# One transformer layer with 4-bit weights: attention's weighted sum in two halves of the array, and a dequantisation of five passes and a clamp

**Profiler page.** The page is one execution under the profiler, slowest core; times in us unless marked ns, Lnnn a source line. Parts: engine busy times, 40 slices in busy tenths (PEclk is TensorE's granted clock), DMA queues, the critical chain, the costliest instruction groups (busy, mean ns, idle before and its releaser), DMA issues.

```text
span 203.3 us, 2322 instructions; the slowest of 8 cores (201.0 to 203.3 us)
## 1 busy us (share of the span) xinstructions
PE 184.0 (91%) x876; PEld 134.4 (66%) x876; DVE 111.3 (55%) x148; ACT 148.5 (73%) x145; POOL 17.4 (9%) x30
## 2 busy tenths in 40 slices
PE   7849999998639999999959999999999999999970
PEld 7538878743418888885648866677666777667720
DVE  7973677985950353754995073525525370716054
ACT  3022869939946899989998999999999999980000
POOL 8940000000040000000030000000000000000011
PEclk9988999999856999999997888888888888888887
DMA  4999999400299999583087828794877516000002
GB/s 102 235 290 319 318 189 189 119 6 0 75 270 177 196 197 210 125 175 134 0 155 176 197 94 172 157 271 42 224 152 224 126 31 155 0 3 2 0 0 103
DMA packets 7963, 28.50 MB, mean 140 GB/s; under 512 B 1104, under 2 KB 3216, under 8 KB 7696
## 3 DMA queue, kind: packets, MB, share of 16 engines
q1 hardware_dynamic: 7824, 28.32, 58.7%
q10 hardware_dynamic: 128, 0.03, 0.1%
HBM read 27.79 MB, written 0.52 MB: 139 GB/s over the span
## 4 chain that ended last, share of the span: by engine, by line
PE 68%; ACT 17%; DVE 7%; issue 4%; ACTq 3%; POOLq 0%; POOL 0%
PE ps_s L569 29%; PE ps_o L733 14%; PE ps_o L679 9%; ACT aside L107 7%; PE ps_x L586 6%; DVE place L516 5%; ACT w_rest L107 4%; ACT w_first L107 4%; PE ps_o L602 3%; PE ps_s L626 3%; ACTq L392 3%; PE ps_s L630 3%; DVE place L509 1%; PE ps_x L626 1%; PE ps_x L630 1%
## 5 line engine op out<-in xcount | busy, mean ns | idle before, releaser
L107 ACT ACTIVATE w_rest<-w_rest 128x1536 f32<-128x1536 f32 (+1 forms) x33 | 48.7, 1475 | 0.0
L569 PE MATMUL ps_s<-xt,w_rest 128*128 128x256 f32 x176 | 48.1, 436 | 0.0
L569 PEld LDWEIGHTS ps_s<-xt,w_rest 128*128 128x128 f32 x176 | 39.2, 222 | 12.8 <-issue 6.7
L107 ACT ACTIVATE aside<-aside 128x1536 f32<-128x1536 f32 x28 | 41.3, 1473 | 0.0
L553 DVE TENSOR_TENSOR hid<-ps_s,silu_g 128x256 f32<-128x256 f32 x14 | 5.9, 425 | 41.4 <-PE ps_s L569 41.4
L679 PE MATMUL ps_o<-pt,v 128*128 128x128 f32 (+1 forms) x128 | 24.9, 342 | 2.2 <-ACT pt L412 2.2
L115 DVE SCALAR_TENSOR_TENSOR w_rest<-aside,w_rest 128x1536 f32<-128x1536 f32 x11 | 19.3, 1754 | 12.0 <-ACT w_rest L107 12.0
L733 PE MATMUL ps_o<-w_rest,hid 128*128 128x512 f32 x44 | 24.8, 699 | 0.0
L679 PEld LDWEIGHTS ps_o<-pt,v 128*128 128x128 f32 x128 | 21.7, 202 | 4.8 <-ACT pt L412 2.7
L120 DVE SCALAR_TENSOR_TENSOR w_rest<-w_rest,scales 128x1536 f32<-128x1536 f32 x11 | 19.3, 1758 | 0.4
L107 ACT ACTIVATE aside<-w_rest 128x1536 f32<-128x1536 int32 x11 | 16.2, 1473 | 1.8 <-DMA w_rest<-q_codes 1.8
(11 more groups left out here) (76 smaller groups left out, 230.8 us busy)
## 6 DMA issues: line engine op xcount, KB each, us to landing
scales<-absmax SPq DMA_DIRECT2D x28, 384.0 KB, 6.7
w_rest<-q_codes SPq DMA_DIRECT2D x11, 768.0 KB, 8.2
w_first<-q_codes SPq DMA_DIRECT2D x3, 768.0 KB, 17.9
wv<-w_t SPq DMA_DIRECT2D x1, 1024.0 KB, 14.2
wo<-w_t SPq DMA_DIRECT2D x1, 1024.0 KB, 23.4
wq<-w_t SPq DMA_DIRECT2D x1, 768.0 KB, 8.5
wk<-w_t SPq DMA_DIRECT2D x1, 768.0 KB, 10.9
x_in<-x_t SPq DMA_DIRECT2D x2, 256.0 KB, 3.8
```

What stands on the lines that cost most here:

```text
L107: self.nc.scalar.activation(to, source, ACT.Prelu, bias=bias, scale=scale, alpha=slope).then_inc(self.bent[chain], 1)
L569: done = nc.tensor.matmul(out, left, right, start=n == 0, stop=n == len(parts) - 1)
```

**Old kernel.**

| what | value |
|---|---|
| time, median of 3 runs | 205.61 us (205.52 to 205.7) |
| the profiled execution: its own time, its span | 205.08 us, 203.3 us |
| mean granted TensorE clock, slowest core | 0.873 |
| busy PE, PEld, DVE, ACT, POOL | 184.0, 134.4, 111.3, 148.5, 17.4 us |
| chain that ended last, by engine | PE 68%, ACT 17%, DVE 7%, issue 4%, ACTq 3% |
| a Prelu pass on a tile (line 107) | 84 passes, mean 1471 to 1475 ns |
| join and scale of a tile (lines 115, 120) | 28, mean 1753 to 1758 ns |
| PV weight loads (line 679) | 128, mean 202 ns |
| granted clock from 125 to 200 us | 0.81 |

**Task.**

```python
q, k, v = (x @ W.T + b for W, b in ((Wq, bq), (Wk, bk), (Wv, bv)))       # 256 x 512, 32 heads of 16
scores = einsum('bhqd,bhkd->bhqk', q, k) / sqrt(16)                      # causal mask
out = einsum('bhqk,bhkd->bhqd', softmax(scores), v)
x = layernorm(x + out @ Wo.T + bo)
Wg, Wu, Wd = (NF4_CODE[codes] * absmax_of_each_64 for codes, absmax in (gate, up, down))   # 1792 hidden
x = layernorm(x + (silu(x @ Wg.T) * (x @ Wu.T)) @ Wd.T)
```

**Patch.** PV takes 64 weight columns a head (values of 16 features beside ones) in place of 128; the two heads of a pair write the two halves of the array's output partitions. The softmax sums and the products therefore lie in blocks of 32 partitions, copied and multiplied by four instructions a group in place of two. The dequantisation takes chains of four and one Prelu passes and a clamp on VectorE, which then subtracts. The placing matrix is cast in 6 instructions in place of 24, and GpSimd fills v behind them, in four pieces. The row maxima are turned at other points, into banks of ps_o, and their DMAs are issued from GpSimd's program in place of ScalarE's. The step lists are new. Constants of the bends are left out below.

```diff
-OGROUP = 4
-VW = P + HD
+OGROUP = 2
+VW = P // 2 + HD
...
-ACT_STEPS = [("bend", chain, i) for i in range(BENT) for chain in (1, 0)]
-DVE_STEPS = [("join",), ("scale",)]
+DVE_STEPS = [("clamp",), ("join",), ("scale",)]
+ACT_STEPS = [(0, 0), (1, 0), (0, 1), (0, 2), (0, 3)]
...
+        if kind == "clamp":
+            dve.wait_ge(self.bent[0], len(BENDS[0]) * (u + 1))
+            self.nc.vector.tensor_scalar(aside, aside, HIGH, LOW, ALU.min, ALU.max).then_inc(self.clamped, 1)
+        elif kind == "join":
+            dve.wait_ge(self.bent[1], len(BENDS[1]) * (u + 1))
+            dve.wait_ge(self.clamped, u + 1)
+            self.nc.vector.scalar_tensor_tensor(weights, weights, FLOOR, aside, ALU.max,
+                                                ALU.subtract).then_inc(self.joined, 1)
...
-    'act': [0, 0, 0, 0, 0, 0, 0, 2, 0, 1, 0, 2, 0, 2, 0, 2, 0, 9, 0, 0, 0, 1, 0, 1, 1, 0, 0, 1, 1, 1, 0, 0, 1, 1, 0,
-         0, 1, 2, 9, 1, 0, 2, 4, 4, 4, 4, 4, 4, 4, 4, 4, 4, 3, 0, 0],
+    'act': [0, 0, 0, 0, 0, 0, 0, 2, 0, 2, 0, 2, 0, 1, 0, 1, 3, 4, 0, 0, 0, 0, 1, 0, 1, 0, 0, 0, 1, 0, 0, 0, 0, 1, 1,
+         0, 0, 1, 8, 0, 0, 2, 4, 4, 4, 4, 4, 4, 4, 4, 4, 3, 0, 0, 0],
...
-            nc.gpsimd.memset(v[:], 0.0).then_inc(ones_set, 1)
-            pool.wait_ge(ones_set, 1)
+            pool.wait_ge(place_done, 6)
+            for t in range(QT):
+                for a in range(2):
+                    nc.gpsimd.memset(v[:, t, a], 0.0).then_inc(ones_set, 1)
+            pool.wait_ge(ones_set, 2 * QT)
...
+            for half in range(2):
+                pool.wait_ge(rows_copied, half + 1)
+                pool.wait_ge(reduced, HALF * (half + 1))
+                for e in range(2):
+                    row = stack_q[64 * e + 3 * HD:64 * e + 3 * HD + 1, HALF * half:HALF * (half + 1)]
+                    for t in range(QT):
+                        first = (2 * t + e) * HALF
+                        pool.dma_start(row[:, :, t * P:(t + 1) * P].bitcast(F32),
+                                       max_rows[first:first + HALF, half].bitcast(F32)).then_inc(max_loaded[half], 16)
...
                 for a in range(2):
-                    to, other = slice(64 * a, 64 * a + 64), slice(64 - 64 * a, 128 - 64 * a)
-                    done = nc.scalar.activation(sums[to, f % 2], ps_o[f % 2][other, L * a:L * (a + 1)], ACT.Copy)
+                    for e in range(2):
+                        to, other = 64 * e + 32 * a, 64 * e + 32 - 32 * a
+                        done = nc.scalar.activation(sums[to:to + 32, f % 2],
+                                                    ps_o[f % 2][other:other + 32, L * a:L * (a + 1)], ACT.Copy)
...
             for w, parts in ((0, (0, 1, 0)), (1, (0, 0, 1))):
                 for c, part in enumerate(parts):
-                    for g in range(PAIRS // KT):
-                        nc.vector.tensor_copy(place[:, w, part, g, :, c], features_of[:, g]).then_inc(place_done, 1)
+                    nc.vector.tensor_copy(place[:, w, part, :, :, c], features).then_inc(place_done, 1)
...
-                for e in range(2):
-                    a, c = divmod(2 * i + e, OGROUP)
-                    for keys in range(2):
-                        done = nc.tensor.matmul(ps_o[f % 2][:, L * a + P * keys:L * (a + 1)], v[:, keys, f, a, P * c:P * (c + 1)],
-                                                pt[:, g % SCORES, e, L * keys:L + P * keys], start=c == 0 and keys == 0,
-                                                stop=c == OGROUP - 1 and keys == 1)
+                a, c = divmod(i, OGROUP)
+                for keys in range(2):
+                    for e in range(2):
+                        done = nc.tensor.matmul(ps_o[f % 2][64 * e:64 * e + 64, L * a + P * keys:L * (a + 1)],
+                                                v[:, keys, a, 2 * f + e, 64 * c:64 * c + 64],
+                                                pt[:, g % SCORES, e, L * keys:L + P * keys],
+                                                start=c == 0 and keys == 0, stop=c == OGROUP - 1 and keys == 1)
...
-            turn_maxima(0)
             for t, gs in zip((1, 0), MAXES_BESIDE_VALUES):
                 project_values(t)
                 for g in gs:
                     measure_scores(g)
+                if t:
+                    turn_maxima(0)
             for g in range(PAIRS):
-                if g == 2:
+                score(g)
+                if g == 0:
                     turn_maxima(1)
-                score(g)
```

More of the change, by code:

```diff
@@ L34 @@
 EPS = 1e-5
[L39 to L44, removed]
+BENDS = (((1.0, -3.623000860214233, -1.5524663925170898), (1.0, -8.011879920959473, 1.194050669670105),
+          (1.0, 2.389882087707520, 1.0564296245574951), (1.0, 3.340425491333008, 0.07293721288442612)),
+         ((1.785808563232422, -12.519354820251465, 0.38981902599334717),))
+LOW, HIGH = -0.23634162545204163, 7.847691535949707
+FLOOR, SHIFT, NORM = -3.618070363998413, 0.025875419378280640, 0.15513598918914795
 TILE = 3 * D
@@ L68, in __init__ @@
         self.bent = [sem(f"bent{chain}") for chain in range(2)]
+        self.clamped = sem("clamped")
         self.joined, self.scaled, self.down_done = sem("joined"), sem("scaled"), sem("down_done")
@@ L93, in load, with act_step @@
                      row).then_inc(self.scales_loaded[u % SCALES], 16)
-    def act_step(self, act, u, kind, chain, i):
+    def act_step(self, act, u, chain, i):
         weights, aside = self.tiles.whole(u), self.aside[:, u % ASIDE]
-        to = aside if chain else weights
+        to = weights if chain else aside
         if i == 0:
             act.wait_ge(self.loaded[u], 16)
-            if chain and u >= ASIDE:
+            if chain == 0 and u >= ASIDE:
                 act.wait_ge(self.joined, u - ASIDE + 1)
@@ L103, in act_step @@
         else:
-            act.wait_ge(self.bent[chain], BENT * u + i)
+            act.wait_ge(self.bent[chain], len(BENDS[chain]) * u + i)
             source = to
@@ L110, in dve_step @@
     def dve_step(self, dve, u, kind):
[L111 to L116, removed]
+        weights, aside = self.tiles.whole(u), self.aside[:, u % ASIDE]
+        if kind == "clamp":
[6 more added lines that the diff above has]
+                                                ALU.subtract).then_inc(self.joined, 1)
         else:
@@ L142 @@
     'sp': [0, 0, 1, 0, 1, 5, 0, 35],
-    'act': [0, 0, 0, 0, 0, 0, 0, 2, 0, 1, 0, 2, 0, 2, 0, 2, 0, 9, 0, 0, 0, 1, 0, 1, 1, 0, 0, 1, 1, 1, 0, 0, 1, 1, 0,
-         0, 1, 2, 9, 1, 0, 2, 4, 4, 4, 4, 4, 4, 4, 4, 4, 4, 3, 0, 0],
-    'dve': [0, 0, 0, 0, 0, 0, 0, 0, 0, 0, 0, 0, 0, 0, 0, 0, 0, 0, 0, 0, 0, 1, 0, 0, 0, 0, 1, 0, 0, 1, 0, 0, 0, 0, 3,
-         1, 1, 0, 2, 0, 2, 0, 2, 2, 0, 2, 2, 0, 2, 2, 0, 2, 2, 0, 0, 0, 0],
+    'act': [0, 0, 0, 0, 0, 0, 0, 2, 0, 2, 0, 2, 0, 1, 0, 1, 3, 4, 0, 0, 0, 0, 1, 0, 1, 0, 0, 0, 1, 0, 0, 0, 0, 1, 1,
+         0, 0, 1, 8, 0, 0, 2, 4, 4, 4, 4, 4, 4, 4, 4, 4, 3, 0, 0, 0],
+    'dve': [0, 0, 0, 0, 0, 0, 0, 0, 0, 0, 0, 0, 0, 0, 0, 0, 0, 1, 0, 0, 0, 0, 0, 0, 0, 0, 1, 0, 0, 1, 0, 0, 0, 0, 6,
+         0, 2, 0, 1, 0, 3, 3, 2, 1, 3, 3, 2, 3, 1, 3, 3, 2, 1, 0, 0, 0, 0],
 }
@@ L184, in build @@
         wo = sb("wo", [P, KT, D], F32)
-        v = sb("v", [P, QT, KT, 2, OGROUP * VW], F32)
+        v = sb("v", [P, QT, 2, 2 * KT, OGROUP * VW], F32)
         red = sb("red", [P, PAIRS, 2, 3], F32)
@@ L262, in values_of @@
             start = OGROUP * HD * (1 - a if ones else a)
-            return v[:, :, :, a].rearrange("p t f (c n) -> p t f c n", c=OGROUP)[:, :, :, :, start:start + HD]
+            return v[:, :, a].rearrange("p t g (c n) -> p t g c n", c=OGROUP)[:, :, :, :, start:start + HD]
         def max_scores(g):
@@ L379, in copy_stack, with copy_rows @@
                     nc.scalar.activation(to, bank, ACT.Identity, bias=one_row[:]).then_inc(stacked["act"], 1)
-            def spread_maxima(half):
+            def copy_rows(half):
                 act.wait_ge(rows_done, half + 1)
-                nc.scalar.activation(max_rows[:, half], ps_x[half][0:QT * 2 * HALF, 0:P], ACT.Copy,
+                nc.scalar.activation(max_rows[:, half], ps_o[half][0:QT * 2 * HALF, 0:P], ACT.Copy,
                                      scale=-1.0).then_inc(rows_copied, 1)
-                act.wait_ge(rows_copied, half + 1)
-                act.wait_ge(reduced, HALF * (half + 1))
-                for e in range(2):
[L389 to L393, removed]
             act.wait_ge(ident_done, 1)
@@ L405, in _ @@
                 fill()
-                spread_maxima(half)
+                copy_rows(half)
             for g in range(PAIRS):
@@ L451, in normalise_heads @@
                 for a in range(2):
-                    rows = slice(64 * a, 64 * a + 64)
-                    done = nc.vector.tensor_tensor(at_t[rows, f], ps_o[f % 2][rows, L * a:L * (a + 1)],
-                                                   inverses[rows, f % 2], ALU.mult)
+                    for e in range(2):
```

(35 more changed lines are left out.)

**Effect.** Run time went down by 5.3%.

| what | before | after |
|---|---|---|
| time, median | 205.66 us (205.52 to 205.88) | 196.02 us (193.84 to 196.98) |
| ratio, 95% interval | | 0.9465 [0.9376, 0.9555], about 194.7 us |
| profiled execution: time, span | 205.08 us, 203.3 us | 193.84 us, 192.0 us |
| slowest core's granted TensorE clock | 0.873 | 0.865 |
| busy PE, DVE, ACT | 184.0, 111.3, 148.5 us | 176.7, 121.8, 135.1 us |

The account below looks back on a forecast made before the run. The prediction took a chain that changes engine as the bound up to the feed-forward part, then TensorE. Terms 3 + 5.5 + 9 + 2 - 1.5 = 18 us gave 187.5 us, range 182.5 to 195 us.

Parts of the forecast that it names:

- halves of the array that run one after the other: PV in attention: case in which the two array halves do not run at once; time about 195 us, no chance given.
- ahead of the softmax (11 to 7 or 8): Before the first exponential: 7 or 8 ScalarE passes in place of 11, DMA issues moved to GpSimd; 5.5 us in the sum.
- after attention (9 to 8): From the last sums to the feed-forward part: 9 passes become 8, one VectorE pass goes; about 2 us gained.
- the 9 us for PV in halves over 16 pairs: Attention: both array halves run at once, a pair falls from 2.01 to about 1.45 us; 9 us gained over 16 pairs.
- The price of a pair: Attention: a pair takes about 1.45 us in place of 2.01, PV 0.7 us, or 0.9 with exposed weight loads.
- 1.5 us off for the four smaller copies and products of a group: Attention: smaller copies of the sums and products give back about 1.5 us of the gain.
- The start: First projections: six larger casts, GpSimd's fill of v behind them; about 3 us of 3.6 gained, limited by weights landing next.
- The first exponential: Before the softmax: the first exponential runs at about 51 us in place of 59.83, with VectorE's maxima ending last.
- Nothing is made shorter in the feed-forward part: From 109.27 us TensorE is busy to the end; four ScalarE passes stay under its 6.3 us a tile, so no gain there.

Follow-up runs that it names:

- the first comparison: The changed kernel measured beside the kernel before, for the first time: ratio 0.9465 [0.9376, 0.9555], medians 196.02 against 205.66 us.

**Why the prediction was right in direction and wrong in its largest term.**

The forecast was 187.5 us; the ratio of the first comparison gives about 194.7 us, just inside the upper end of the range of 182.5 to 195 us. Of the 18 us expected, some 11 came. That the time lies inside the range is luck in part: about 195 us was what the forecast gave for halves of the array that run one after the other, and they ran at once.

**The main cause of the gain is the sixth ScalarE pass of each tile left out, with the places of the other five.** With six passes and their lists put back into the changed kernel the ratio to the kernel before was 0.9977 [0.9927, 1.0026]; with five passes alone in the kernel before it was 0.9463 [0.9386, 0.9541], and with the whole change on the same chip 0.9351 [0.925, 0.9452]; the last two intervals overlap. The forecast gave passes only parts of two terms, ahead of the softmax (11 to 7 or 8) and after attention (9 to 8). The traces show most of them gone from attention: from the first exponential to the end of the last PV ScalarE did 11 passes before and does 6 now (slowest cores). From 60 to 76 us it was busy for 15.79 us on the slowest core and 15.74 on core 1, TensorE for 15.41 and 12.99, so its work sets the pace of attention as well. Five passes and PV in halves shortened attention only together: 33.4 us before and with five passes alone, 33.7 with all but the passes, 32.3 with all but the halves, 28.6 with everything (averages of eight cores).

**The step that failed is the 9 us for PV in halves over 16 pairs.** The price of a pair was right: 1.50 us against an expected 1.45, PV 0.80 against 0.7 to 0.9. The Trainium skill ("TensorEngine Tiling (Array Packing)", section "Key Properties") states that different tiles of the array can load weights and multiply in parallel; the trace agrees, with 0.80 us for the PV that took 1.41. But attention shortened by 5.4 us (33.2 to 27.8 us, the averages of eight cores), not by 16 x 0.56, and with PV alone put back to the whole array it was only 3.7 us longer. ScalarE's exponentials, passes and copies took over as the bound; and on the slowest core TensorE ran its first pairs at a granted clock of 0.50 from 52 to 56 us, after it had waited for the maxima (on two of the eight cores the clock was 1.00 there).

**What PV gained was then given back before the feed-forward part.** The forecast took 1.5 us off for the four smaller copies and products of a group and expected 2 us of gain from the passes; together that is half a microsecond of gain, and 1.4 us was lost (16.3 to 17.7 us from the last PV to the feed-forward part). The passes gave more than expected there: with five passes alone in the kernel before, this stretch took 13.4 us. The halves took more: 18.0 us, against 13.4 with PV alone put back to the whole array. A group's copies and products take 1.54 and 1.72 us in place of 0.77 and 0.86, and the last PV ends before the third group's products are made, so TensorE waits 2.40 us, the granted clock falls (0.69 from 80 to 84 us), and the projection takes 8.88 us where 7.03 us had been enough. With small matmuls in the idle time the clock stayed at 1.00, the projection took 7.11 us and the stretch 15.8: of the 4.6 us some 2.2 are the clock's and the rest the wait's. With PV put back alone attention took 32.3 us in place of 28.6, and the ratio was 0.929 [0.9242, 0.9338]: PV in halves was worth nothing in these runs.

**The start was right, for one of the two reasons named.** The forecast put six larger casts in place of 24 and GpSimd's fill of v behind them, and expected about 3 us, limited by the weights that land next; the fourth projection began at 16.10 us in place of 18.76, when wk had landed. With 24 casts again, but the fill of v behind them, the casts took 2.14 us in place of 9.55, so the fill's place and not the number of casts made the difference.

**The first exponential was right in time; what it is worth hangs on what bounds attention.** It was forecast at 51 us, over 8 us earlier, and came at 51.60. With the DMA issues put back on ScalarE it ran 3.1 us later in the changed kernel, and the feed-forward part started only 0.7 us later: attention made up 1.6 us and the stretch behind it 0.8. With PV on the whole array an earlier one counted for more. The changed kernel with PV alone put back has what five passes alone have, and beside them the casts, the fill, the maxima's turning points and their issues as changed; its first exponential ran 4.5 us earlier (51.7 against 56.2), its feed-forward part started 5.5 us earlier (97.4 against 102.9), and the intervals of the ratios, 0.929 and 0.9463, do not meet. So what came beyond the passes came from these and not from PV in halves; they were not taken apart further.

**"Nothing is made shorter in the feed-forward part" held only at the clock of that trace.** At a granted clock of 0.81 the part took 87.4 us before and 87.6 after. At 1.00 TensorE waited for the last two tiles in the kernel before (1.38 and 3.10 us on one core), so ScalarE bounded the part, and it fell from 80.3 us (six cores; two others started it at a lower clock) to 75.6. The forecast left out that the bound there depends on the clock.

The shares were taken apart with the feed-forward part at a clock of 1.00. At 0.81 the pass less can only act through the start of that part, and its share there was not measured by itself: in the runs at 1.00 five passes alone brought that start forward by 5.9 us and all but the passes by 0.7 us, the whole change by 10 us there and 12 us in the first comparison.

**What to carry to other kernels.**

Sum the busy time of the engine that would bound a stage next before pricing a faster one: of 9 us expected from TensorE in attention 3.7 came, and none without the passes that left ScalarE at the same time (33.7 us with all but them). When one engine finishes a stage earlier, look at what it waits for next, and at which clock it runs after the wait. Read a bound at each clock that the traces show; a stage that TensorE bounds at 0.81 may be ScalarE's at 1.00.

**What the runs showed of the hardware.**

A cast on VectorE of 32 elements a partition lasted 7868 ns while GpSimd filled a tile for 7777 ns, and 168 to 180 ns without the fill beside it: it stood still for the whole instruction. The Trainium skill ("SBUF — State Buffer", section "SBUF: two separate sides") states that the port pair these two engines share is locked for a whole instruction by the one that starts first, where VectorE's instruction is in a mode with two ports. The trace agrees on the whole instruction; it does not show the mode, nor who came first (the two records start 0.06 us apart).

From 120 to 160 us, in the feed-forward part, the granted clock was 0.81 on every core in the first comparison and 1.00 on every core in the later traces but one, for the same kernels: the kernel before took 205.66 us in the first and 198.59 in a later comparison (medians). In that one trace, with the small matmuls, two cores of a die had 0.81 and the other two 1.00. Which condition sets it, the chip among them, was not settled. The Trainium skill ("TensorE: Matmul & The Clock Gate", section "Seeing it yourself") states a third clock of 13/16 of full, to which a peak-current limit takes the whole die. The ratio agrees with 0.81, the whole die does not agree with that one trace, and no run here shows what set it off.
